# Two-layer network on one core: attention's sum of squares and the order of its rounding steps, and how far ahead the mixture's row numbers are copied

## Chip, cores and metric

One core of a Trainium2 chip (trn2). The metric is the device time of one execution in microseconds (us); the time of the kernel before is the median of three runs. Instruction times are from one profiled execution.

## What is computed

Two layers over x of 8 sequences of 512 tokens with 512 features (4096 tokens, 32 tiles of 128), everything in float32. Each layer modulates, mixes along the sequence, and adds a mixture of experts. The change touches two places of the second layer. The first is the front of its attention block; the second is the end of its mixture:

```python
h = _layernorm(x) * (1 + ca) + sa          # x = x2 below: x1 + gb * z of layer 0
# attention block: residual = h
g = rmsnorm(h) * attn_norm_w               # sum of squares of each row of h
q, k, v = g @ w_qkv.T                      # 32 heads of 16, rope on q and k
P = softmax(mask(q @ k.T / 4))             # causal, inside blocks of 128 tokens
r1 = h + (P @ v) @ w_o.T                   # the output sum
...
gates = the two largest of softmax(x @ router_w + router_b), made to sum to 1
out = x3 + gb * ((sum over e of gates_e * gelu(x @ expert_w[e] + b[e])) @ out_w + out_b)
```

Since the blocks of the mask have 128 tokens, each tile's attention stays inside the tile.

## The kernel before, in words

The kernel is one program of consecutive stages (modulation, state space, expert choice, attention, gated network, mixture), each a function with a block of its own; a stage begins when the one before has ended on all engines. Within a stage each of the five engines has its own instruction stream, written out by hand, and they meet only at semaphores. So an engine does its steps in exactly the order of its function, and a step that waits holds back everything behind it. SyncE (its queue is called SP in the profile) issues the plain loads and stores, GpSimd the indirect gathers.

**Attention (function `attention`, line 1165).** 32 tiles T, unrolled for the first and last eight, with a loop over pairs of batches (8 tiles) between them, which runs twice. Products are made in three passes of matmuls (`three_pass`, lines 777 to 779), from a high part, rounded on ScalarE, and a low part, subtracted on VectorE. Three PSUM banks `a_work` are used in turn, 15 uses a tile, of which use number u goes to bank u % 3. TensorE waits for `free` of a bank before it writes the next use. The uses of a tile are: q and k (0, 1), four late probabilities of the tile before (2 to 5), v (6), q and k turned (7, 8), g turned (9), the output product (10), and four early probabilities (11 to 14).

What each engine does for tile T, in order, as far as the change and the reasoning touch it:

- TensorE (`step`, line 1720): q and k of tile T+1; scores of groups 4 to 7; the late probabilities of T-1 turned; v of T+1; the weighing of T-1 (second half); q and k turned; g of T+2 turned (`turn_g`); output product of T-1 (`project_out`, waits for the context's low part); the early probabilities of T turned (the second of them goes to g's bank, so it waits for `g_low`); scores of groups 0 to 3 of T+1; the weighing of T, first half.
- ScalarE (`step`, line 1436): exponentials of groups 0 to 3 (`exps`, L1417, four instructions a group, each with a readback of its sum); copies of the four late turned probabilities of T-1 (`probs_turned`, L1425); exponentials of group 4; copy of v; context's high part (`ctx_high`, L1391); copies of q and k; exponentials of group 5; g's high part (`g_high`, L1386); four early copies; exponentials of groups 6 and 7; the sum of squares of tile T+3 (`sum_squares`, L1382).
- VectorE (line 1565): masks (`masked`, L1534) and minima (`least`, L1526) of groups 0 to 3, with inversions of the sums (`invert`, L1540) and rope of T+1 between them; masks and minima of groups 4 and 5; `make_g` (L1496); mask 6; the context's low part (`ctx_low`, L1505); mask 7; minima 6 and 7; inversion 4; `front` of tile T+3 (x2 in L1471, bn_stats in L1475, aggregate in L1479); the output sum (`finish`, L1545); inversion 5; g's low part of T+2 (`g_low`, L1501); `centre` of T+3 (L1486, then, after GpSimd's rstd, L1490, which makes h).
- GpSimd (line 1351): scalings of the probabilities by the inverse sums (`scale`, L1339), the two small steps of `rms_of` after group 0, rope's additions, and, behind the scaling of group 4, the two small steps of `rstd_of` for tile T+3 (L1317, L1319); then the scaling of group 5.
- SyncE: for each tile the store of the output sum of T-1, the loads of tile T+4, the store of x2 of T+3.

The sum of squares of a tile is needed by `rms_of`, after that by `make_g`.

**End of the mixture (function `mixture`, line 2314).** The experts' outputs of all 72 slot tiles lie sorted in DRAM. For each of the 32 token tiles T: VectorE copies the tile's two row numbers per token to `slots_now` (`slot_copy`, L2662, four buffers); GpSimd issues two gathers of 128 rows of 2 KB, into `m_x` and into a part of `ex_hi` (`gather`, L2526, four buffers); ScalarE weighs the first (`weigh_first`, L2567); VectorE adds the second (`combine`, L2668); TensorE turns the sum (L2758), ScalarE and VectorE split it (L2562, L2674), TensorE multiplies by out_w in 12 matmuls and adds the bias (L2767); VectorE finishes with two steps (L2680, L2684) and SyncE stores. The gather's conditions are these lines:

```python
pool.wait_ge(s["slot_now"], T + 1)
at_least(pool, s["combined"], T - 3)
```

Before the loop VectorE copies the row numbers of tiles 0 to 3, and does `combine` of tiles 0 and 1. In the loop, at tile T, it does the low part of T+1, `combine` of T+2, the row numbers of T+4, and `finish` of T-1. By the code, then, the row numbers of tile T+4 wait in VectorE's queue behind `combine` of tile T+2.

Of the kernel before, what the change touches and what calls it, by code (L numbers as in the profile page):

```python
# [10 lines left out]
ALU = mybir.AluOpType  # L11
ACT = mybir.ActivationFunctionType
# [6 lines left out]
TT = SEQ // P  # L19
# [31 lines left out]
def at_least(eng, sem, value):  # L51

    if isinstance(value, int) and value <= 0:
        return
    eng.wait_ge(sem, value)
# [1109 lines left out]
def attention(nc, d):  # L1165
# [209 lines left out]
    def _(act):  # L1375
        act.wait_ge(s["const_set"], 2)
        act.wait_ge(s["const_in"], 16 * 6)

        def sum_squares(F, tf):
            act.wait_ge(s["h_done"], F + 1)  # L1380
            at_least(act, s["ms_done"], F)
            nc.scalar.activation(square[:], h[:, tf], ACT.Square, accum_out=ssq[:]).then_inc(s["ssq_done"], 1)  # L1382

        def g_high(F):
            reads(act, F - 2, G)
            nc.scalar.copy(g_hi[:], work_ps[G % 3][:]).then_inc(s["g_hi_done"], 1)  # L1386
# [37 lines left out]
            at_least(act, s["pv_done"], T * 4 + n // 4 * 2)  # L1424
            nc.scalar.copy(probT[:, n % 4], work_ps[u % 3][:]).then_inc(free[u % 3], 1)  # L1425

        sum_squares(0, 0)
        sum_squares(1, 1)
        g_high(0)
        copy_v(0, 0)  # L1430
        copy_q(0)
        copy_k(0)
        g_high(1)
        sum_squares(2, 2)

        def step(T, t, b, edge):
            for n in range(4):
                exps(T, t, n)
            if edge != 0:
                for n in range(4, 8):  # L1440
                    probs_turned(T - 1, n)
            exps(T, t, 4)
            if edge != TILES - 1:
                copy_v(T + 1, (t + 1) % TT)
            if edge != 0:
                ctx_high(T - 1)
            if edge != TILES - 1:
                copy_q(T + 1)
                copy_k(T + 1)
            exps(T, t, 5)  # L1450
            if edge is None or edge < TILES - 2:
                g_high(T + 2)
            for n in range(4):
                probs_turned(T, n)
            exps(T, t, 6)
            exps(T, t, 7)
            if edge is None or edge < TILES - 3:
                sum_squares(T + 3, (t + 3) % TT)

        over_tiles(act, step)  # L1460
        for n in range(4, 8):
# [4 lines left out]
    def _(dve):  # L1466
        def front(F, tf, b):
            dve.wait_ge(s["x1_in"], (F + 1) * 16)
            dve.wait_ge(s["z_in"], (F + 1) * 16)
            at_least(dve, s["x2_stored"], (F - 1) * 16)  # L1470
            nc.vector.scalar_tensor_tensor(out=x2[:, tf % 2], in0=z[:, tf % 2], scalar=d["w_tok"][:, tf, bass.ds(b, 1)],  # L1471
                                           in1=x1[:, tf % 2], op0=ALU.mult, op1=ALU.add).then_inc(s["x2_done"], 1)
            dve.wait_ge(s["x2_done"], F + 1)
            at_least(dve, s["mv_done"], F)
            nc.vector.bn_stats(stats[:], x2[:, tf % 2]).then_inc(s["stats_done"], 1)  # L1475
            dve.wait_ge(s["stats_done"], F + 1)
            at_least(dve, s["centred"], F)
            hold(dve, s["pause"])
            nc.vector.bn_aggr(mv[:], stats[:]).then_inc(s["mv_done"], 1)  # L1479

        def centre(F, tf, b, par):
            dve.wait_ge(s["mv_done"], F + 1)
            dve.wait_ge(s["rep_in"], (b + 1) * 16)
            at_least(dve, s["r1_done"], F - 3)
            at_least(dve, s["g_done"], F - 3)
            nc.vector.scalar_tensor_tensor(out=h[:, tf], in0=x2[:, tf % 2], scalar=mv[:, 0:1], in1=rep[:, par, 1],  # L1486
                                           op0=ALU.subtract, op1=ALU.mult).then_inc(s["centred"], 1)
            dve.wait_ge(s["centred"], F + 1)
            dve.wait_ge(s["rstd_done"], F + 1)
            nc.vector.scalar_tensor_tensor(out=h[:, tf], in0=h[:, tf], scalar=small[:, 1:2], in1=rep[:, par, 0],  # L1490
                                           op0=ALU.mult, op1=ALU.add).then_inc(s["h_done"], 1)

        def make_g(F, tf):
            dve.wait_ge(s["rms_done"], F + 1)
# [55 lines left out]
        dve.wait_ge(s["const_in"], 16 * 6)  # L1550
        dve.wait_ge(s["const_set"], 2)
        front(0, 0, 0)
        centre(0, 0, 0, 0)
        make_g(0, 0)
        front(1, 1, 0)
        centre(1, 1, 0, 0)
        g_low(0)
        rope(0, 0, 0)
# [1 line left out]
        make_g(1, 1)  # L1560
        g_low(1)
        front(2, 2, 0)
        centre(2, 2, 0, 0)

        def batch(b, par, last):
            for t in range(TT):
# [32 lines left out]
                masked(T, t, 7)  # L1599
                least(T, t, 6)  # L1600
                least(T, t, 7)
                invert(T, t, 4)
                if edge is None or edge < TILES - 3:
                    front(*ahead)
                if edge != 0:
                    finish(T - 1, (t - 1) % TT)
                invert(T, t, 5)
                if edge is None or edge < TILES - 2:
                    g_low(T + 2)
                if edge is None or edge < TILES - 3:  # L1610
                    centre(*ahead, par ^ ((t + 3) // TT))

# [701 lines left out]
def mixture(nc, d):  # L2314
# [265 lines left out]
    def _(dve):  # L2580
# [105 lines left out]
        for T in range(4):  # L2686
# [9 lines left out]
        dve.wait_ge(s["ob_split"], 5)  # L2696
        nc.vector.scalar_tensor_tensor(out=ob_rows, in0=ob_low, scalar=ident[0:2, 1:2], in1=ob_first, op0=ALU.mult,
                                       op1=ALU.add).then_inc(s["ob_ready"], 1)
        combine(0, 0, 0)
        combine(1, 1, 0)  # L2700
        c_low(0, 0)

        def batch(b, par, last):
            for t in range(TT):
# [3 lines left out]
                    c_low(T + 1, (t + 1) % TT)  # L2708
                if edge is None or edge < TILES - 2:
                    combine(T + 2, (t + 2) % TT, b + (t + 2) // TT)  # L2710
                if edge is None or edge < TILES - 4:
                    slot_copy(T + 4, t)
                if edge != 0:
                    finish(T - 1, (t - 1) % TT, b + (t - 1) // TT, par ^ ((t - 1) // TT & 1))

# [159 lines left out]
```

## Time and profile before

| what | us |
|---|---|
| median of 3 runs | 3241.03 (3235.91 to 3242.24) |
| the profiled execution | 3241.25 |
| its span, first to last instruction | 3239.1 |
| TensorE busy | 2682.3 (83%) |
| VectorE busy | 2046.0 (63%) |
| ScalarE busy | 1648.9 (51%) |
| GpSimd busy | 1575.8 (49%) |
| mean granted TensorE clock | 0.921 of full |

Busy shares are means over stages with different limits, so they do not say what a stage waits for. In the rows below times count from the start of the span, an instruction's duration can overlap the next one's start by a tenth of a microsecond, and "[0.92 <-PE ...]" is idle time of the engine ahead of the instruction and what ended it. PE is TensorE, DVE VectorE, ACT ScalarE, POOL GpSimd, SP SyncE.

### The profile page before, as it was taken

What the parts mean: (1) busy time and instruction counts of PE and PEld (TensorE: products, weight loads), DVE (VectorE), ACT (ScalarE), POOL (GpSimd) and SP (SyncE); (2) the same over time, 40 slices, a digit from 0 to 9 for tenths busy, and PEclk for the clock granted to TensorE, in tenths of its full rate; (3) what the DMA queues carried; (4) which work ended last, traced back from release to release, by engine and by line L of the source; (5) the groups of instructions that cost most, each with busy time, mean ns of one, the idle gap of its engine ahead of it and who ended that gap; (6) DMA issues with size and microseconds to landing.
All of it is one profiled execution on the core that took longest, in us unless ns stands there. A gap on an engine that the chain in (4) does not pass through costs nothing. (4 is left out here: it accounts for less than half of the span.)

```text
span 3239.1 us, 58705 instructions
## 1 busy us (share of the span) xinstructions
PE 2682.3 (83%) x18432; PEld 2181.6 (67%) x18433; DVE 2046.0 (63%) x3347; ACT 1648.9 (51%) x4241; POOL 1575.8 (49%) x1459
## 2 busy tenths in 40 slices
PE   5388888888877925898888898699999998399877
PEld 1277777777765614777767776488888887278655
DVE  2389898898875465888878886344444444234445
ACT  0488777887853303888878888311111111133321
POOL 0289999999985623555545554211112122440143
PEclk9599999999998957999999999899999998699898
DMA  3212221122123311111111110321122221664465
GB/s 158 62 50 82 83 81 59 64 83 73 57 74 120 118 50 66 47 60 41 60 48 47 49 52 15 127 68 47 69 72 75 75 75 59 216 200 163 160 198 195
DMA packets 139010, 282.88 MB, mean 87 GB/s; under 512 B 19490, under 2 KB 21026, under 8 KB 137572
## 3 DMA queue, kind: packets, MB, share of 16 engines
q1 hardware_dynamic: 126484, 238.56, 21.9%
q0 software_dynamic: 12256, 40.90, 3.8%
q8 instruction: 147, 2.41, 0.3%
q14 instruction: 123, 1.01, 0.1%
HBM read 188.77 MB, written 90.64 MB: 86 GB/s over the span
## 5 line engine op out<-in xcount | busy, mean ns | idle before, releaser
L345 POOL TENSOR_TENSOR state_out<-state,c_row 128x512 f32<-128x512 f32 x512 | 656.1, 1314 | 66.6 <-DVE state L516 48.0
L516 DVE TENSOR_TENSOR_SCAN state<-decay,drive_ps 128x512 f32<-128x512 f32 x512 | 599.2, 1203 | 84.3 <-PE drive_ps L643 60.7
L1339 POOL TENSOR_TENSOR a_prob<-a_prob,a_inv 128x512 f32<-128x512 f32 x256 | 291.8, 1140 | 340.6 <-DVE a_inv L1540 339.7
L1417 ACT ACTIVATE a_prob<-a_prob,a_top 128x128 f32<-128x128 f32 x1024 | 397.3, 401 | 6.6 <-DVE a_top L1526 6.6
L430 ACT ACTIVATE decay<-delta,a_neg 128x512 f32<-128x512 f32 x512 | 355.1, 714 | 79.9 <-DVE state L516 79.3
L654 PE MATMUL y_ps<-ssm_ident,state_out 128*128 128x128 f32 x2048 | 318.6, 282 | 50.2 <-POOL state_out L345 39.6
L654 PEld LDWEIGHTS y_ps<-ssm_ident,state_out 128*128 128x128 f32 x2048 | 237.5, 144 | 109.8 <-POOL state_out L345 88.5
L424 ACT ACTIVATE u_times_b<-delta_xT,bT 128x512 f32<-128x512 f32 x320 | 227.9, 712 | 5.8 <-PE drive_ps L645 5.8
L2006 ACT CAST f_a_hi<-f_turned 128x512 fp32r<-128x512 f32 x64 | 34.4, 589 | 378.8 <-PE f_turned L2226 378.8
L645 PE MATMUL drive_ps<-ssm_ident,u_times_b 128*128 128x128 f32 x1280 | 202.1, 284 | 25.3 <-ACT u_times_b L424 13.3
L643 PE MATMUL drive_ps<-diag_b,delta_xT 128*128 128x128 f32 x1536 | 205.6, 278 | 5.9 <-DVE state L516 4.7
L1417 ACT ACTIVATION_READ_ACCUMULATOR a_prob<-a_prob,a_top 128x1 f32 x1024 | 204.3, 200 | 0.0
L1641 PE MATMUL a_work<-a_ident,a_prob 128*128 128x128 f32 x1024 | 139.6, 280 | 76.9 <-DVE a_g_lo L1501 52.1
L643 PEld LDWEIGHTS drive_ps<-diag_b,delta_xT 128*128 128x128 f32 x1536 | 188.2, 193 | 9.2 <-DVE state L516 7.7
L1534 DVE TENSOR_TENSOR a_prob<-a_mask,a_score 128x512 f32<-128x512 f32 x256 | 167.4, 674 | 37.1 <-PE a_score L1678 31.1
L1641 PEld LDWEIGHTS a_work<-a_ident,a_prob 128*128 128x128 f32 x1024 | 114.1, 143 | 99.4 <-issue 53.0
L645 PEld LDWEIGHTS drive_ps<-ssm_ident,u_times_b 128*128 128x128 f32 x1280 | 155.0, 147 | 35.1 <-DVE state L516 15.5
L1425 ACT COPY a_probT<-a_work 128x512 f32<-128x512 f32 x256 | 133.7, 589 | 80.8 <-PE a_work L1641 80.7
L777 PE MATMUL a_work<-w_qkv_hi,a_g_lo 128*128 128x512 f32 x384 | 161.5, 421 | 13.5 <-PEq L1628 8.9
L2526 POOL DMA_INDIRECT m_x<-scratch_sorted_y,m_slots x32 | 40.6, 1267 | 262.2 <-DMA scratch_sorted_y<-m_y 184.3
L1526 DVE TENSOR_REDUCE a_top<-a_prob 128x4 f32<-128x512 f32 x256 | 167.3, 674 | 0.0
L778 PE MATMUL a_work<-w_qkv_lo,a_g_hi 128*128 128x512 f32 x384 | 155.2, 404 | 1.3 <-issue 1.3
(341 smaller groups left out, 6733.4 us busy)
## 6 DMA issues: line engine op xcount, KB each, us to landing
c_row<-scratch_c_rows SPq DMA_DIRECT2D x128, 256.0 KB, 3.2
m_x<-scratch_sorted_h SPq DMA_DIRECT2D x72, 256.0 KB, 2.6
scratch_sorted_y<-m_y SPq DMA_DIRECT2D x72, 256.0 KB, 2.1
wmod_sb<-in_L_wmod SPq DMA_DIRECT2D x2, 6144.0 KB, 24.7
x_in<-in_x_rows SPq DMA_DIRECT2D x8, 1024.0 KB, 5.9
x_res<-in_x_rows SPq DMA_DIRECT2D x8, 1024.0 KB, 6.5
scratch_x<-x_res SPq DMA_DIRECT2D x8, 1024.0 KB, 5.5
b_x<-scratch_x SPq DMA_DIRECT2D x8, 1024.0 KB, 7.4
```

The costliest lines, as they stand in the source:

```text
L345: nc.gpsimd.tensor_tensor(out_n[:, i % RING], state[:, i % RING], c_row[:, n % 4], ALU.mult).then_inc(s["out_done"], 1)
L424: nc.scalar.mul(u_times_b[:, k % 2, tt], uT[:, par, tt], bT[:, par, tt, n:n + 1]).then_inc(s["scaled_done"], 1)
L430: nc.scalar.activation(decay[:, i % RING], delta[:, par, j], ACT.Exp, scale=a_neg[:, j, n:n + 1]).then_inc(s["decay_done"], 1)
L516: nc.vector.tensor_tensor_scan(state[:, slot], decay[:, slot], drive_ps[bank_of(i)][:], 0.0, ALU.mult, ALU.add).then_inc(s["scan_done"], 1)
L643: last = nc.tensor.matmul(out, uT[:, par, t, cols], diag[:, DIAGONAL.index(n) % 3, t], start=True, stop=True)
L645: last = nc.tensor.transpose(out, u_times_b[:, SCALED.index(n) % 2, t, cols], ident[:])
L654: last = nc.tensor.matmul(y_ps[t][:, j * P:(j + 1) * P], out_n[:, i % RING, t * P:(t + 1) * P], ident[:], start=(i == 0), stop=(i >= UN - ...
L1339: nc.gpsimd.tensor_tensor(prob[:, i], prob[:, i], inv[:, i].rearrange("p (a k) -> p a k", k=1).broadcast_to([P, 4, P]), ALU.mult).then_inc ...
L1417: last = nc.scalar.activation(prob[:, i, k], prob[:, i, k], ACT.Exp, scale=-1.0, bias=top[:, i, k:k + 1], accum_out=sums[:, i, k:k + 1])
L1526: nc.vector.tensor_reduce(top[:, i], prob[:, i], AX.X, ALU.min).then_inc(s["top_done"], 1)
L1534: nc.vector.tensor_tensor(prob[:, place(t, n)], mask[:].rearrange("p (a k) -> p a k", a=1).broadcast_to([P, 4, P]), score_ps[n % 4][:], AL ...
L1641: last = nc.tensor.transpose(out[:, j], src[:, j * P:(j + 1) * P], ident[:])
```

## The change

In attention: the sum of squares is made by VectorE behind `centre`, as one scalar_tensor_tensor (h * 1.0 * h) with accumulation, no longer by ScalarE. `front` is split: x2 stays where it was, the statistics form `statistics`. VectorE's `g_low` moves from behind inversion 5 to ahead of inversion 4, `finish` stands ahead of the statistics, and ScalarE's `g_high` ahead of the exponentials of group 5. In the mixture, the row numbers of tiles 4 and 5 are copied in the prologue behind the first two `combine`s, and the loop copies those of T+6, behind `combine` of T+2.

```diff
--- before.py
+++ after.py
@@ -1376,11 +1376,6 @@
         act.wait_ge(s["const_set"], 2)
         act.wait_ge(s["const_in"], 16 * 6)
 
-        def sum_squares(F, tf):
-            act.wait_ge(s["h_done"], F + 1)
-            at_least(act, s["ms_done"], F)
-            nc.scalar.activation(square[:], h[:, tf], ACT.Square, accum_out=ssq[:]).then_inc(s["ssq_done"], 1)
-
         def g_high(F):
             reads(act, F - 2, G)
             nc.scalar.copy(g_hi[:], work_ps[G % 3][:]).then_inc(s["g_hi_done"], 1)
@@ -1424,14 +1419,11 @@
             at_least(act, s["pv_done"], T * 4 + n // 4 * 2)
             nc.scalar.copy(probT[:, n % 4], work_ps[u % 3][:]).then_inc(free[u % 3], 1)
 
-        sum_squares(0, 0)
-        sum_squares(1, 1)
         g_high(0)
         copy_v(0, 0)
         copy_q(0)
         copy_k(0)
         g_high(1)
-        sum_squares(2, 2)
 
         def step(T, t, b, edge):
             for n in range(4):
@@ -1447,15 +1439,13 @@
             if edge != TILES - 1:
                 copy_q(T + 1)
                 copy_k(T + 1)
-            exps(T, t, 5)
             if edge is None or edge < TILES - 2:
                 g_high(T + 2)
+            exps(T, t, 5)
             for n in range(4):
                 probs_turned(T, n)
             exps(T, t, 6)
             exps(T, t, 7)
-            if edge is None or edge < TILES - 3:
-                sum_squares(T + 3, (t + 3) % TT)
 
         over_tiles(act, step)
         for n in range(4, 8):
@@ -1470,6 +1460,8 @@
             at_least(dve, s["x2_stored"], (F - 1) * 16)
             nc.vector.scalar_tensor_tensor(out=x2[:, tf % 2], in0=z[:, tf % 2], scalar=d["w_tok"][:, tf, bass.ds(b, 1)],
                                            in1=x1[:, tf % 2], op0=ALU.mult, op1=ALU.add).then_inc(s["x2_done"], 1)
+
+        def statistics(F, tf):
             dve.wait_ge(s["x2_done"], F + 1)
             at_least(dve, s["mv_done"], F)
             nc.vector.bn_stats(stats[:], x2[:, tf % 2]).then_inc(s["stats_done"], 1)
@@ -1489,6 +1481,10 @@
             dve.wait_ge(s["rstd_done"], F + 1)
             nc.vector.scalar_tensor_tensor(out=h[:, tf], in0=h[:, tf], scalar=small[:, 1:2], in1=rep[:, par, 0],
                                            op0=ALU.mult, op1=ALU.add).then_inc(s["h_done"], 1)
+            dve.wait_ge(s["h_done"], F + 1)
+            at_least(dve, s["ms_done"], F)
+            nc.vector.scalar_tensor_tensor(out=square[:], in0=h[:, tf], scalar=1.0, in1=h[:, tf], op0=ALU.mult, op1=ALU.mult,
+                                           accum_out=ssq[:]).then_inc(s["ssq_done"], 1)
 
         def make_g(F, tf):
             dve.wait_ge(s["rms_done"], F + 1)
@@ -1550,9 +1546,11 @@
         dve.wait_ge(s["const_in"], 16 * 6)
         dve.wait_ge(s["const_set"], 2)
         front(0, 0, 0)
+        statistics(0, 0)
         centre(0, 0, 0, 0)
         make_g(0, 0)
         front(1, 1, 0)
+        statistics(1, 1)
         centre(1, 1, 0, 0)
         g_low(0)
         rope(0, 0, 0)
@@ -1560,6 +1558,7 @@
         make_g(1, 1)
         g_low(1)
         front(2, 2, 0)
+        statistics(2, 2)
         centre(2, 2, 0, 0)
 
         def batch(b, par, last):
@@ -1599,14 +1598,16 @@
                 masked(T, t, 7)
                 least(T, t, 6)
                 least(T, t, 7)
+                if edge is None or edge < TILES - 2:
+                    g_low(T + 2)
                 invert(T, t, 4)
                 if edge is None or edge < TILES - 3:
                     front(*ahead)
                 if edge != 0:
                     finish(T - 1, (t - 1) % TT)
+                if edge is None or edge < TILES - 3:
+                    statistics(*ahead[:2])
                 invert(T, t, 5)
-                if edge is None or edge < TILES - 2:
-                    g_low(T + 2)
                 if edge is None or edge < TILES - 3:
                     centre(*ahead, par ^ ((t + 3) // TT))
 
@@ -2696,8 +2697,9 @@
         dve.wait_ge(s["ob_split"], 5)
         nc.vector.scalar_tensor_tensor(out=ob_rows, in0=ob_low, scalar=ident[0:2, 1:2], in1=ob_first, op0=ALU.mult,
                                        op1=ALU.add).then_inc(s["ob_ready"], 1)
-        combine(0, 0, 0)
-        combine(1, 1, 0)
+        for T in range(2):
+            combine(T, T, 0)
+            slot_copy(T + 4, T)
         c_low(0, 0)
 
         def batch(b, par, last):
@@ -2708,8 +2710,8 @@
                     c_low(T + 1, (t + 1) % TT)
                 if edge is None or edge < TILES - 2:
                     combine(T + 2, (t + 2) % TT, b + (t + 2) // TT)
-                if edge is None or edge < TILES - 4:
-                    slot_copy(T + 4, t)
+                if edge is None or edge < TILES - 6:
+                    slot_copy(T + 6, (t + 2) % TT)
                 if edge != 0:
                     finish(T - 1, (t - 1) % TT, b + (t - 1) // TT, par ^ ((t - 1) // TT & 1))
```

## Rows read from the trace of the kernel before

**Rows 1.** Windows: the stages; busy us, TensorE clock, DMA share, GB/s at the end.

```profile
1400.00:1950.00 550.00, 489.28 (x5016) 392.44 (x5020) 446.65 (x887) 464.98 (x1849) 298.00 (x319) 0.99 0.15 51
3056.00:3239.00 183.00, 136.28 (x544) 99.40 (x544) 89.11 (x162) 39.14 (x64) 73.62 (x64) 0.87 0.61 197
```

**Rows 2.** Timeline, VectorE, one attention tile: start us, duration us, what, [idle before].

```profile
1513.57 0.69 DVE L1505 TENSOR_TENSOR a_ctx_lo<-a_ctx_ps,a_ctx_hi 128x512 fp32r<-128x512 f32 x1 [2.42 <-ACT a_ctx_hi L1391]
...
1516.80 0.69 DVE L1475 BATCH_NORM_STATS2 a_stats<-a_x 128x6 f32<-128x512 f32 x1
1517.68 0.18 DVE L1479 BATCH_NORM_AGGREGATE a_mv<-a_stats 128x2 f32<-128x6 f32 x1 [0.18 <-DVE a_stats L1475]
1517.88 0.69 DVE L1545 TENSOR_TENSOR a_r<-a_work,a_h 128x512 f32<-128x512 f32 x1
...
1518.82 0.66 DVE L1501 TENSOR_TENSOR a_g_lo<-a_work,a_g_hi 128x512 fp32r<-128x512 f32 x1
...
1522.28 1.28 DVE L1534 TENSOR_TENSOR a_prob<-a_mask,a_score 128x512 f32<-128x512 f32 x2 [0.92 <-PE a_score L1678]
1523.48 0.68 DVE L1526 TENSOR_REDUCE a_top<-a_prob 128x4 f32<-128x512 f32 x1
```

**Rows 3.** Timeline, ScalarE, the same tile.

```profile
1501.52 0.40 ACT L1417 ACTIVATE a_prob<-a_prob,a_top 128x128 f32<-128x128 f32 x1
...
1507.68 2.02 ACT L1425 COPY a_probT<-a_work 128x512 f32<-128x512 f32 x4
...
1524.76 0.63 ACT L1382 ACTIVATE a_square<-a_h 128x512 f32<-128x512 f32 x1
...
1525.37 0.40 ACT L1417 ACTIVATE a_prob<-a_prob,a_top 128x128 f32<-128x128 f32 x1
```

**Rows 4.** Timeline, TensorE, the same tile.

```profile
1508.40 0.63 PE L1641 MATMUL a_work<-a_ident,a_prob 128*128 128x128 f32 x4 [0.73 <-ACT a_probT L1425]
...
1517.19 0.60 PE L1641 MATMUL a_work<-a_ident,a_prob 128*128 128x128 f32 x4
1519.54 1.53 PE L1641 MATMUL a_work<-a_ident,a_prob 128*128 128x128 f32 x12 [1.74 <-DVE a_g_lo L1501]
```

**Rows 5.** Timeline, TensorE, the mixture's first combined tiles.

```profile
3073.70 0.66 PE L2758 MATMUL m_turn<-m_ident,m_comb 128*128 128x128 f32 x4
...
3081.24 0.66 PE L2758 MATMUL m_turn<-m_ident,m_comb 128*128 128x128 f32 x4
```

**Rows 6.** The combined tile m_comb: ns min/median/max, first and last start us.

```profile
L2758 PE MATMUL m_turn<-m_ident,m_comb x128: 272/273/476, 3065.3 to 3226.2; 128*128 128x128 f32 x128
```

**Rows 7.** The chain that ended last, two tiles of it: start us, us, what.

```profile
3131.01 0.74 DVE m_comb L2668
...
3134.43 5.94 DMA ex_hi<-scratch_sorted_y,m_slots
...
3142.32 0.74 DVE m_comb L2668
```

**Rows 8.** Waits in the mixture's last part: us in total, times, longest.

```profile
POOL m_x L2526 <- DVE m_slots L2662: 74.9, 21, 7.1
```

**Rows 9.** Timeline, GpSimd, the tile of rows 2 to 4.

```profile
1518.98 1.04 POOL L1339 TENSOR_TENSOR a_prob<-a_prob,a_inv 128x512 f32<-128x512 f32 x1
```

**Rows 10.** Groups by line, VectorE, whole span: busy us, mean ns, idle before.

```profile
L1486 DVE SCALAR_TENSOR_TENSOR a_h<-a_x,a_mv,a_rep 128x512 f32<-128x512 f32 x32 | 36.2, 1131 | 0.1
...
L1490 DVE SCALAR_TENSOR_TENSOR a_h<-a_h,a_small,a_rep 128x512 f32<-128x512 f32 x32 | 24.7, 772 | 3.5 <-POOL a_small L1319 2.5
...
L1048 DVE DVE_READ_ACCUMULATOR b_junk<-b_by_e,b_cand 128x1 f32 x30 | 2.5, 83 | 0.0
```

**Rows 11.** Timeline, TensorE, at attention's loop back edge.

```profile
1647.06 0.79 PE L777 MATMUL a_work<-w_qkv_hi,a_g_lo 128*128 128x512 f32 x1 [4.60 <-issue]
...
1650.99 0.63 PE L779 MATMUL a_work<-w_qkv_hi,a_g_hi 128*128 128x512 f32 x1
1651.42 0.63 PE L777 MATMUL a_work<-w_qkv_hi,a_g_lo 128*128 128x512 f32 x1
```

## The prediction

> **What bounds the kernel now.** I read the stages first [rows 1]: the attention stage (32 tiles; here a stretch of 550 us) and the last part of the mixture (gather, combine, project; 32 tiles in 183 us). No engine is full in either, so both must be chains of waits, and I looked for the loop that sets the pace of each.
>
> **Attention, one tile.** Follow the loop through three engines, each read in order of time [rows 2 to 4]. The period is what lies between the first exponentials of two tiles on ScalarE: 1501.52 to 1525.37, so 23.85 us. ScalarE starts to copy the turned late probabilities at 1507.68. TensorE, whose fourth late turn needs that bank, resumes at 1508.40 and does v and the weighing, ScalarE rounds the context, and VectorE starts its low part at 1513.57: 5.89 us. VectorE then does a mask, minima, statistics and the output sum, and only at 1518.82 the low part of g: 5.25. TensorE stands idle for 1.74 us for exactly that, since the second early turn goes into g's bank, and goes on at 1519.54: 0.72. ScalarE copies three turned banks, does two groups of exponentials and the square at 1524.76, and begins the next tile at 1525.37: 5.83. From there to the next late copy it is 1507.68 - 1501.52 = 6.16. The sum, 5.89 + 5.25 + 0.72 + 5.83 + 6.16 = 23.85, is the period: this loop is the pace. VectorE has slack in it, 2.42 us before the context's low part and 0.92 before the next mask.
>
> **Mixture's end.** The transposes of tiles 2 and 4 begin at 3073.70 and 3081.24, so 3.77 us a tile [rows 5]: their rows had been fetched in advance, and this is TensorE's own pace at full clock. The last transposes (tile 31) start at about 3226.0 [rows 6], so the other 27 tiles take (3226.0 - 3081.24) / 27 = 5.36 us each. The chain that ended last says why [rows 7]: a combine at 3131.01, a gather that lands in 5.94 us, the combine two tiles on at 3142.32: 11.31 us for two tiles. GpSimd stands 74.9 us waiting for row numbers [rows 8] that VectorE copies only after the combine of tile T+2, though the buffer was free after the combine of tile T.
>
> **The change in attention.** (a) The square leaves ScalarE: 0.61 us of its queue (1524.76 to 1525.37). (b) g's high part comes ahead of the sixth exponentials. It need not wait there: TensorE turns g ahead of the output product, which ends at 1517.19, some 2.8 us after it began. The sixth exponentials end 0.5 us later, and the first early copy behind them waits for TensorE's turn of 1517.19 in any case. (c) g's low part comes right behind the last minimum, about 2.4 us after the context's low part instead of 5.25, and ends at 3.0; TensorE wants it at 4.1 (0.46 behind the turn of 1517.19), so its 1.74 us of idleness goes. (d) The output sum comes ahead of the statistics. (e) VectorE gets the sum of squares.
>
> ScalarE alone would now allow 23.85 - 1.74 - 0.61 = 21.5 us. Late next is VectorE, whose way to the next mask grows. Counted from the context's low part at 0, with 0.6 us for each step of 128x512 as between the rows: that step, a mask and two minima until 2.4, g's low part until 3.0, an inversion and x2 until 3.7. The output sum needs the output product, which ends 3.8 after 0 (1517.19, and its last matmul draining), so it starts at 3.9; it takes 0.85 with its wait (1517.88 to the inversion just ahead of 1518.82): 4.8. bn_stats 0.69 and a wait of 0.19: 5.65. From the aggregate's start to the scaling behind GpSimd's two small steps it is 1518.98 - 1517.68 = 1.30 [rows 9]: 6.95. An inversion and the first centring step lie beside those. The second centring step starts now together with GpSimd's scaling of a group. What such an overlap costs is shown by the first centring step, L1486, which has it today: 1131 ns in the mean against 772 of L1490, its like [rows 10]. I take 1.2, so 8.2. Then the sum of squares: nothing of this form is in the trace. From below its price is the plain form's 0.75, also with two sources in SBUF; from above twice that (a pass for each source) and a readback. I take 0.75 plus the readback of 0.08 [rows 10], near the plain form, as that is its nearest row: 9.03. So the mask comes at 9.03 instead of 8.71, without the 0.92 us of slack. The first minimum starts 1.20 later and takes 0.7, the exponentials start at 10.95, and 10.95 + 6.16 + 5.89 = 23.0. That is 0.87 us less per tile; times 30 tiles, **-26 us**. Bounds: without a slowed centring step -1.3 per tile, so -39; with a square of 1.58 us -0.1 per tile, so -3.
>
> The Trainium skill (Vector Engine (DVE) Microarchitecture Reference, Points that are easy to get wrong) has a rule against this: such an instruction "with two non-bf16 SBUF sources halves throughput", as no port is left for the accumulator. By that the square would take some 1.5 us and the attention would gain next to nothing. The plain ones here show no halving; no row has one that accumulates.
>
> Queues that are passed: on SyncE the x2 signal comes 0.6 us later and the output sum's earlier or equal, both with a tile's time to spare; GpSimd's scaling of the fifth group comes 0.6 us later and is wanted half a tile on. No DMA is added. The stall at the loop's back edge (4.60 us on TensorE [rows 11]) stays.
>
> **The change in the mixture.** Row numbers of tile T+6 are copied right after combine T+2, whose buffer they use, so the same loop of 11.31 us spans four tiles instead of two: 2.83 a tile. It bounds no longer. Work per tile in the stretch [rows 1]: VectorE 89.11 / 32 = 2.8, GpSimd 73.62 / 32 = 2.3, DMA 0.61 x 183 / 32 = 3.5 us at full share, TensorE 3.77. So TensorE is next, with DMA at 93% close behind. Landings will take longer, but even 11 us would do with four tiles in flight. I take 4.0 us, between 3.77 and 4.6 (DMA engines that reach three quarters of their full share): 27 x (5.36 - 4.0) = **-37 us**, bounds -43 and -20. Two more copies in the prologue cost nothing: GpSimd is still issuing the first gathers.
>
> **Sum.** The profiled execution took 3241.25 us, level with the median of 3241.03. 3241.2 - 26 - 37 = **3178 us**. All bounds together: -82 to -23, so 3159 to 3218.
>
> **The rivals.**
> 1. VectorE takes over attention entirely: the square needs 1.58 us. Attention gives 3, total 3241 - 3 - 37 = 3201. For: the sum above has spent VectorE's slack. Against: plain forms run at 0.75. The skill's rule above is this case. 14%.
> 2. DMA takes over the mixture's end: the gathers in flight double, and the share of 0.61 is a mean. At 4.6 us a tile, 3241 - 26 - 20 = 3195. Against: by the code the first four tiles' gathers go out together today, too, and TensorE kept 3.77 on them. 13%.
> 3. Slower: TensorE's clock falls in attention. After 4.60 us of idleness a matmul's pitch is 0.43 us (1650.99 to 1651.42) [rows 11], the 1.2 GHz level, against about 0.23 at full clock. TensorE has 21.4 us of work (23.85 - 1.74 - 0.73 [rows 4]), so its idleness, now in two pieces, becomes one of 1.6 us ahead of the fourth late turn. If that drops the clock, 12 matmuls of v (12 x 0.2) and the weighing (1 us) behind it are on the loop: 3.4 us a tile, 102 in all, 3178 + 102 = 3280. It decides against the change from 63 / 30 = 2.1 us a tile on. Against: idle pieces of 1.74 us leave the clock at 0.99 [rows 1]. 4%.
> 4. The edits do not do what they say: the mixture's tiles wait for something else (x3 loads behind stores on SyncE) and keep 5.36 us, and rival 1 holds as well: 3241 - 3 = 3238. 4%.
>
> **Chances.** My forecast has 65%. A measurement of this kernel can tell about 0.2% (6.5 us) from no change. Faster: 65 + 14 + 13 = 92%; same 4% (rival 4); slower 4% (rival 3). The range of 3156 to 3208 takes in both parts at their best and rivals 1 and 2; they hold at once only rarely.
>
> **What would show it.** In attention: TensorE waits no more for a_g_lo; ScalarE waits for a_top before the first exponentials; no 0.92 us before the mask; 23.0 us a tile; the square at 0.75 or at 1.5 us; L1490 at about 1.2 us. In the mixture: GpSimd's waits for m_slots nearly gone, transposes 3.8 to 4.1 us apart, DMA share above 0.75. Wrong if an attention tile takes above 23.6 us, or if the end of the mixture shrinks by less than 20 us.

## The result, and the profile after

The changed kernel takes 3200.12 us (median of 4 runs, 3198.09 to 3203.22) where the kernel before takes 3238.99 in the runs beside it: a ratio of 0.9881, 95% interval 0.9864 to 0.9898, so 39 us less. The forecast was 63 less, inside its range. In the two profiled executions the span falls by 42 us. The mixture gave what was forecast, 36 us; the attention stage gave about 4 instead of 26 (its first x2 starts 1.6 us earlier in the profile, the next stage's first step 5.2). None of these 4 comes from the pace of the tiles: 27 intervals between the context's low parts, the loop's edge and the last three tiles left out, take 644.8 us in the changed kernel and 643.3 before. The one interval at the loop's edge is shorter (30.0 instead of 32.5), and so are the first and last tiles.

**The mixture's end.** First the tile of the combined sums in the changed kernel (ns min/median/max, first and last start), then two stages by windows (columns as in [rows 1]), then waits (us in total, times, longest):

```profile
L2760 PE MATMUL m_turn<-m_ident,m_comb x128: 272/273/473, 3060.2 to 3185.0; 128*128 128x128 f32 x128
```

```profile
3050.00:3197.00 147.00, 123.80 (x544) 89.56 (x544) 87.91 (x162) 38.85 (x64) 66.61 (x64) 0.94 0.77 245
1400.00:1950.00 550.00, 506.07 (x4975) 398.66 (x4974) 470.51 (x935) 455.68 (x1797) 306.52 (x319) 0.97 0.14 49
```

```profile
POOL m_x L2527 <- DVE m_slots L2663: 40.4, 26, 2.6
DVE m_y L2685 <- DMA out_dram<-m_y: 21.9, 15, 2.2
...
ACT m_x L2568 <- DMA ex_hi<-scratch_sorted_y,m_slots: 13.3, 4, 8.5
```

From the first to the last transpose it is 124.7 us now and was 160.7 [rows 6]. GpSimd's waiting for row numbers is down from 74.9 [rows 8] to 40.4 us in pieces of at most 2.6, none of which anybody waits for: ScalarE meets only four late gathers, in the first four tiles. TensorE's tiles stand 3.77 us apart from the third to the sixteenth, as in [rows 5], then mostly 3.8 to 4.8; the mean from the fifth tile on is 4.0, the forecast's number. What is late in the slow half is VectorE's last step, which waits 21.9 us in all for earlier stores; the DMA share is 0.77 (0.61 before).

**Attention.** VectorE in one tile of the changed kernel, from the context's low part to the next mask and the next context's low part (start us, duration us, what, idle before):

```profile
1509.21 0.69 DVE L1501 TENSOR_TENSOR a_ctx_lo<-a_ctx_ps,a_ctx_hi 128x512 fp32r<-128x512 f32 x1 [1.21 <-ACT a_ctx_hi L1386]
...
1514.91 0.18 DVE L1471 BATCH_NORM_AGGREGATE a_mv<-a_stats 128x2 f32<-128x6 f32 x1 [0.19 <-DVE a_stats L1467]
...
1515.14 0.75 DVE L1478 SCALAR_TENSOR_TENSOR a_h<-a_x,a_mv,a_rep 128x512 f32<-128x512 f32 x1
1516.73 1.45 DVE L1482 SCALAR_TENSOR_TENSOR a_h<-a_h,a_small,a_rep 128x512 f32<-128x512 f32 x1 [0.84 <-POOL a_small L1319]
1518.21 0.69 DVE L1486 SCALAR_TENSOR_TENSOR a_square<-a_h 128x512 f32<-128x512 f32 x1
1518.83 0.09 DVE L1486 DVE_READ_ACCUMULATOR a_square<-a_h 128x1 f32 x1
1518.83 1.28 DVE L1530 TENSOR_TENSOR a_prob<-a_mask,a_score 128x512 f32<-128x512 f32 x2
...
1534.12 0.69 DVE L1501 TENSOR_TENSOR a_ctx_lo<-a_ctx_ps,a_ctx_hi 128x512 fp32r<-128x512 f32 x1 [2.56 <-ACT a_ctx_hi L1386]
```

The way from the context's low part to the mask takes 1518.83 - 1509.21 = 9.62 us, 8.71 before [rows 2], 9.03 by the forecast. GpSimd beside it:

```profile
1515.29 0.69 POOL L1317 TENSOR_SCALAR a_small<-a_mv 128x1 f32<-128x1 f32 x1 [1.38 <-DVE a_mv L1471]
1516.06 0.57 POOL L1319 TENSOR_TENSOR a_small<-a_small,a_minus_half 128x1 f32<-128x1 f32 x1
1516.59 1.04 POOL L1339 TENSOR_TENSOR a_prob<-a_prob,a_inv 128x512 f32<-128x512 f32 x1
```

Two things show here. The first small step of the rstd takes 0.69 us; it starts 0.15 us behind VectorE's first centring step, which reads two tensors of SBUF. The second centring step starts 0.14 us behind GpSimd's scaling and takes 1.45 us. In both cases, and in the others compared in these traces, the instruction that starts second is the slow one, on either engine, where the two overlap, both read SBUF and VectorE's has two sources there. The sum of squares itself is cheap:

```profile
L1486 DVE SCALAR_TENSOR_TENSOR a_square<-a_h x32: 691/692/695, 1230.2 to 1955.6; 128x512 f32<-128x512 f32 x32
L1486 DVE DVE_READ_ACCUMULATOR a_square<-a_h x32: 80/82/85, 1230.8 to 1956.2; 128x1 f32 x32
```

ScalarE and TensorE in the same tile:

```profile
1520.74 0.40 ACT L1412 ACTIVATE a_prob<-a_prob,a_top 128x128 f32<-128x128 f32 x1 [1.92 <-DVE a_top L1522]
...
1526.93 1.53 ACT L1420 COPY a_probT<-a_work 128x512 f32<-128x512 f32 x3
```

```profile
1525.25 0.66 PE L1642 MATMUL a_work<-a_ident,a_prob 128*128 128x128 f32 x4 [0.57 <-DVEq L1517]
1526.95 1.77 PE L1642 MATMUL a_work<-a_ident,a_prob 128*128 128x128 f32 x8 [1.05 <-POOL a_prob L1339]
1528.37 0.77 PE L777 MATMUL a_work<-w_qkv_hi,a_g_lo 128*128 128x512 f32 x1
```

ScalarE starts the exponentials 1.91 us behind the mask, copies the late probabilities 6.19 later, and VectorE's next low part is at 1534.12, 7.19 us behind: 9.62 + 1.91 + 6.19 + 7.19 = 24.91 us. In most tiles the last term is about 5.9 and the same loop closes in 23.4 to 23.7 us (mean 23.52; 23.82 before). In 7 of the 27 intervals it takes 24.8 to 25.1, as here. The reason is TensorE's clock; its next rows, closer up:

```profile
1529.37 0.63 PE L779 MATMUL a_work<-w_qkv_hi,a_g_hi 128*128 128x512 f32 x1
1529.80 0.63 PE L777 MATMUL a_work<-w_qkv_hi,a_g_lo 128*128 128x512 f32 x1
...
1530.86 0.39 PE L777 MATMUL a_work<-w_qkv_hi,a_g_lo 128*128 128x512 f32 x1
1531.09 0.40 PE L778 MATMUL a_work<-w_qkv_lo,a_g_hi 128*128 128x512 f32 x1
```

Ahead of these TensorE waited 0.57 and 1.05 us, for the second and the third late turn. After that a matmul's pitch is 0.43 us (1529.37 to 1529.80), then 0.23 (1530.86 to 1531.09): the 1.2 GHz level, then 2.4. That is the clock of [rows 11], and it lies on the loop. The granted clock over the stretch is 0.97, against 0.99 in [rows 1]. The second wait's releaser is given here as GpSimd's scaling. But that scaling belongs to the next tile's groups; what ended 0.21 us earlier is VectorE's rope of k, which lay in the bank that the third late turn writes, and in earlier tiles the trace names the rope's own release, L1517, for both waits. The kernel before ran its first three late turns without a wait. One row of the changed kernel, then one of the kernel before:

```profile
1431.39 1.81 PE L1642 MATMUL a_work<-a_ident,a_prob 128*128 128x128 f32 x8 [0.96 <-DVEq L1517]
```

```profile
1506.15 1.53 PE L1641 MATMUL a_work<-a_ident,a_prob 128*128 128x128 f32 x12
```

### The profile page after: what moved, and what is told of

It reads as the page before. It is cut to its first block and busy times, and to the rows that moved or that the text cites. A ratio compares the mean times of both kernels' runs of the same rounds, so it can differ in the third digit from the quotient of the medians.

```text
span 3197.0 us, 58697 instructions
## 1 busy us (share of the span) xinstructions
PE 2687.2 (84%) x18432; PEld 2178.5 (68%) x18433; DVE 2074.6 (65%) x3411; ACT 1634.1 (51%) x4177; POOL 1580.7 (49%) x1459
## 3 DMA queue, kind: packets, MB, share of 16 engines
q1 hardware_dynamic: 126484, 238.56, 22.2%
q14 instruction: 128, 1.05, 0.1%
## 5 line engine op out<-in xcount | busy, mean ns | idle before, releaser
L1642 PE MATMUL a_work<-a_ident,a_prob 128*128 128x128 f32 x1024 | 153.1, 286 | 54.3 <-POOL a_prob L1339 25.2
L1412 ACT ACTIVATION_READ_ACCUMULATOR a_prob<-a_prob,a_top 128x1 f32 x1024 | 196.7, 192 | 0.0
L779 PE MATMUL a_work<-w_qkv_hi,a_g_hi 128*128 128x512 f32 x384 | 157.3, 410 | 0.0
L1930 POOL TENSOR_SCALAR f_small<-f_ssq 128x1 f32<-128x1 f32 x32 | 10.4, 324 | 296.0 <-ACT f_square L1986 296.0
```

The source lines that it names most:

```text
L1412: last = nc.scalar.activation(prob[:, i, k], prob[:, i, k], ACT.Exp, scale=-1.0, bias=top[:, i, k:k + 1], accum_out=sums[:, i, k:k + 1])
L1642: last = nc.tensor.transpose(out[:, j], src[:, j * P:(j + 1) * P], ident[:])
```

## The experiments

All ratios are to the kernel before on the same chip, from five rounds, with 95% intervals. The changed kernel stands at 0.9881. "So many us below" is worked out from these ratios; where two changed kernels are compared, some 7 us either way are left open.

### The two parts alone

The mixture's part alone (`mixture` as changed, `attention` as before):

```diff
-        combine(0, 0, 0)
-        combine(1, 1, 0)
+        for T in range(2):
+            combine(T, T, 0)
+            slot_copy(T + 4, T)
...
-                if edge is None or edge < TILES - 4:
-                    slot_copy(T + 4, t)
+                if edge is None or edge < TILES - 6:
+                    slot_copy(T + 6, (t + 2) % TT)
```

> The kernel before with the mixture part of the change alone. Theory: nearly the whole gain is here, since the first transposes of the combined tiles start 160.7 us before the last ones in the kernel before and 124.7 us in the changed one: 36 us below the kernel before, some 3 to 5 us above the changed kernel. Rival: the attention part gave about half as forecast and the mixture's shortening is partly noise: less than 25 us below the kernel before.

Measured: 3207.71 us, ratio 0.9912 (0.9897 to 0.9927), 28 us below the kernel before. Its transposes span 128.4 us in the profile, 32 less than before. That is between theory and rival in size (36 and below 25), nearer the rival's bound than expected, but seven tenths of the whole gain are here.

The attention part alone (`attention` as changed, `mixture` as before), whose edits are those of the diff:

```diff
-                if edge is None or edge < TILES - 2:
-                    g_low(T + 2)
...
+                if edge is None or edge < TILES - 3:
+                    statistics(*ahead[:2])
```

> The kernel before with the attention part alone. Theory: VectorE's way from the context's low part to the next mask is now 9.6 us instead of the 8.7 of before, a tile takes 23.45 us, and tiles in which TensorE's clock falls take 24.9: some 4 us below the kernel before, with 6 to 9 such tiles. Rival: the falls come from the other stage's code and are absent here: 12 us or more below.

Measured: 3232.85 us, ratio 0.9993 (0.9983 to 1.0004): no difference that can be told, and the theory's 4 us lie inside the interval. The intervals between tiles are 23.4 to 23.7 us with nine of 24.8 to 25.1 among the 27, two more than in the changed kernel's profile. The clock falls come with the attention part, so the rival is out. The two parts alone give 28 and 2 us, both together 39; the gap of some 8 us is about what the intervals leave open, and it is not explained further.

### What VectorE's way is worth: the square back on ScalarE

```diff
-            nc.vector.scalar_tensor_tensor(out=square[:], in0=h[:, tf], scalar=1.0, in1=h[:, tf], op0=ALU.mult, op1=ALU.mult,
-                                           accum_out=ssq[:]).then_inc(s["ssq_done"], 1)
...
             exps(T, t, 7)
+            if edge is None or edge < TILES - 3:
+                sum_squares(T + 3, (t + 3) % TT)
```

> The changed kernel with the sum of squares on ScalarE again, behind the exponentials of group 7. Theory: the way from the context's low part to the next mask sets the tile, and the square has 0.62 us of it; ScalarE with 0.61 us more has 1.9 us of idleness to put it in: a tile of 22.8 to 22.9 us, some 18 us below the changed kernel, and up to 10 more if TensorE's clock no longer falls. Rival: the loop is closed by ScalarE or by the rope waits of TensorE and not by VectorE: within 5 us of the changed kernel.

Measured: 3175.56 us, ratio 0.9822 (0.9808 to 0.9835), 19 us below the changed kernel. The tiles take 22.7 to 22.9 us, no tile is slow, and after the first tiles the clock falls only at the loop's back edge. In the profiles the 27 intervals take 30 us less than in the changed kernel: 0.74 us a tile for the square, and some 10 us for the seven clock falls. So these 19 us are not the square's price alone. The mask now follows the second centring step directly (VectorE):

```profile
1508.91 1.45 DVE L1492 SCALAR_TENSOR_TENSOR a_h<-a_h,a_small,a_rep 128x512 f32<-128x512 f32 x1 [0.83 <-POOL a_small L1319]
1510.29 1.27 DVE L1536 TENSOR_TENSOR a_prob<-a_mask,a_score 128x512 f32<-128x512 f32 x2
```

So the edit that moved the square off ScalarE cost time inside this change: the loop had left ScalarE.

### What the overlap with GpSimd is worth

```diff
-                if edge is None or edge < TILES - 3:
-                    statistics(*ahead[:2])
                 invert(T, t, 5)
+                if edge is None or edge < TILES - 3:
+                    statistics(*ahead[:2])
...
             scale(T, t, 4)
+            scale(T, t, 5)
             if edge is None or edge < TILES - 3:
                 rstd_of(T + 3)
-            scale(T, t, 5)
```

> The changed kernel with inversion 5 on VectorE ahead of the statistics and GpSimd's scaling of group 5 ahead of rstd, so that the scaling no longer runs beside the second centring step. Theory: that step of 1.45 us falls to 0.75, the next mask comes 0.7 us earlier, a tile takes 22.75 us: some 20 us below the changed kernel, or 30 if the clock falls go too. Rival: the second centring step is long because its operand comes late from GpSimd, not because of what runs beside it: it stays at 1.4 us and the time within 3 us of the changed kernel.

Measured: 3178.73 us, ratio 0.9828 (0.9814 to 0.9841), 17 us below the changed kernel, 22.8 to 23.0 us a tile, and no clock falls in them (with the seven falls, the 27 intervals take 28 us less). VectorE, then GpSimd, in one tile:

```profile
1504.92 0.69 DVE L1501 TENSOR_TENSOR a_ctx_lo<-a_ctx_ps,a_ctx_hi 128x512 fp32r<-128x512 f32 x1 [1.23 <-ACT a_ctx_hi L1386]
...
1510.87 0.75 DVE L1478 SCALAR_TENSOR_TENSOR a_h<-a_x,a_mv,a_rep 128x512 f32<-128x512 f32 x1
1512.45 0.75 DVE L1482 SCALAR_TENSOR_TENSOR a_h<-a_h,a_small,a_rep 128x512 f32<-128x512 f32 x1 [0.83 <-POOL a_small L1319]
...
1513.86 1.28 DVE L1530 TENSOR_TENSOR a_prob<-a_mask,a_score 128x512 f32<-128x512 f32 x2
```

```profile
1509.93 1.04 POOL L1339 TENSOR_TENSOR a_prob<-a_prob,a_inv 128x512 f32<-128x512 f32 x1 [0.31 <-DVE a_inv L1536]
1511.05 0.65 POOL L1317 TENSOR_SCALAR a_small<-a_mv 128x1 f32<-128x1 f32 x1
```

The second centring step takes 0.75 us instead of 1.45 and still waits for GpSimd; the way to the mask is 1513.86 - 1504.92 = 8.94. The rival is out: what ran beside the step made it long. The scaling now runs beside bn_stats, at 1.04 us, without harm to either. GpSimd's first small step is still long (0.65), beside the first centring step.

This run says something of the clock too. But for two tiles, TensorE no longer waits for the second late turn, and still waits for the third, as long as in the changed kernel (TensorE, one tile):

```profile
1519.72 1.21 PE L1642 MATMUL a_work<-a_ident,a_prob 128*128 128x128 f32 x8
1521.98 1.31 PE L1642 MATMUL a_work<-a_ident,a_prob 128*128 128x128 f32 x8 [1.04 <-POOL a_prob L1339]
```

The wait for the third late turn alone, then, was not followed by a fall in this kernel. Whether the two waits together are what it takes was not tried by itself.

### The order of the output sum and the statistics

```diff
-                if edge != 0:
-                    finish(T - 1, (t - 1) % TT)
                 if edge is None or edge < TILES - 3:
                     statistics(*ahead[:2])
+                if edge != 0:
+                    finish(T - 1, (t - 1) % TT)
```

> The changed kernel with the output sum behind the statistics again, as in the kernel before; all else as changed. Theory: moving the output sum ahead put 1.0 us in front of bn_stats on VectorE, and by that in front of GpSimd's rstd, for which the second centring step waits; undone, the next mask comes about 8.6 us behind the context's low part instead of 9.6, a tile takes 22.4 to 22.6 us, no clock falls are left: some 30 us below the changed kernel. Rival: an order of steps on one engine that is busy throughout does not matter: within 5 us of the changed kernel.

Measured: 3177.26 us, ratio 0.9808 (0.9793 to 0.9823), 24 us below the changed kernel, 22.6 to 23.1 us a tile, no clock falls. Faster, as the theory said, but by less than its 30; the way to the mask is 8.81 us where it had 8.6. GpSimd's first small step now runs ahead of the first centring step:

```profile
1508.13 0.22 POOL L1317 TENSOR_SCALAR a_small<-a_mv 128x1 f32<-128x1 f32 x1 [0.39 <-DVE a_mv L1471]
```

> The same with the sum of squares on ScalarE as well, so that of the attention part only the moves of g's high and low part are left. Theory: VectorE's way is then about 8.0 us and ScalarE sets the pace with 22.1 us a tile (21.5 and 0.6 for the square): some 40 us below the changed kernel. Rival: the square on VectorE was worth its price, since ScalarE is the full engine now: slower than the kernel with the statistics first and the square on VectorE.

(The edits are the last two but one together: the square on ScalarE, the output sum behind the statistics.) Measured: 3187.16 us, ratio 0.9841 (0.9827 to 0.9855), 13 us below the changed kernel and 11 above the last one. The theory said 22.1 us a tile; it is 23.0 to 23.3, slower than with the square on VectorE. So the theory fell and the rival's outcome came. The trace shows why, TensorE first, then VectorE:

```profile
1510.30 1.04 PE L1648 MATMUL a_work<-a_ident,a_prob 128*128 128x128 f32 x8
1512.49 1.06 PE L1648 MATMUL a_work<-a_ident,a_prob 128*128 128x128 f32 x8 [1.16 <-DVEq L1550]
```

```profile
1506.69 0.69 DVE L1507 TENSOR_TENSOR a_ctx_lo<-a_ctx_ps,a_ctx_hi 128x512 fp32r<-128x512 f32 x1 [2.14 <-ACT a_ctx_hi L1391]
...
1511.60 0.69 DVE L1547 TENSOR_TENSOR a_r<-a_work,a_h 128x512 f32<-128x512 f32 x1
...
1529.86 0.69 DVE L1507 TENSOR_TENSOR a_ctx_lo<-a_ctx_ps,a_ctx_hi 128x512 fp32r<-128x512 f32 x1 [2.35 <-ACT a_ctx_hi L1391]
```

TensorE stands 1.16 us ahead of the third early turn, until VectorE's output sum of 1511.60 is done: that turn writes the bank from which the output sum reads the product. Neither my forecast nor the theory here had this wait. The loop is then: 1506.69 to the output sum at 1511.60, 0.89 to TensorE at 1512.49, ScalarE's copies, exponentials, square and again exponentials, and so to 1529.86, 23.17 us. ScalarE is on it again, so 0.6 us of square costs its full length. The output sum ahead of the statistics does two things, then: it frees TensorE early, and it makes the statistics late.

### The square alone, in the old order

The kernel before with nothing changed but the square's engine:

```diff
-            if edge is None or edge < TILES - 3:
-                sum_squares(T + 3, (t + 3) % TT)
...
+            nc.vector.scalar_tensor_tensor(out=square[:], in0=h[:, tf], scalar=1.0, in1=h[:, tf], op0=ALU.mult, op1=ALU.mult,
+                                           accum_out=ssq[:]).then_inc(s["ssq_done"], 1)
```

> The kernel before with the sum of squares on VectorE alone; no other step is moved and the mixture is as before. Theory: in the old order the loop goes through ScalarE, and VectorE has 0.92 us of slack before the mask for the 0.62 of the square: a tile loses 0.61 us of ScalarE, 23.24 instead of 23.85, some 18 us below the kernel before. Rival: the square on VectorE costs what ScalarE saves, whatever the order: within 5 us of the kernel before.

Measured: 3217.60 us, ratio 0.9942 (0.9929 to 0.9954), 19 us below the kernel before, 23.1 to 23.3 us a tile. VectorE, two tiles:

```profile
1510.83 0.69 DVE L1499 TENSOR_TENSOR a_ctx_lo<-a_ctx_ps,a_ctx_hi 128x512 fp32r<-128x512 f32 x1 [1.78 <-ACT a_ctx_hi L1386]
...
1534.06 0.69 DVE L1499 TENSOR_TENSOR a_ctx_lo<-a_ctx_ps,a_ctx_hi 128x512 fp32r<-128x512 f32 x1 [1.78 <-ACT a_ctx_hi L1386]
```

The same edit gives 19 us here and costs 19 in the changed kernel. That the two numbers are equal is chance, since the cost has the clock falls in it; a tile gains 0.6 us here and loses 0.74 there. The opposite signs are the plainest evidence for which engine the loop goes through in each.

### Both repairs together

The square on ScalarE, and inversion 5 and the scaling of group 5 ahead of the rstd; the output sum stays ahead of the statistics.

> The changed kernel with the square on ScalarE and inversion 5 and GpSimd's scaling of group 5 ahead of the statistics' rstd. The output sum stays ahead of the statistics, since its bank is the one that TensorE's third early turn wants (1.15 us of waiting where it came later). Theory: VectorE's way falls from 9.6 us to 9.6 - 0.6 - 0.7 = 8.3, ScalarE's loop is 22.2 us, and both close at about 22.2 us a tile: some 17 us below the two kernels with one of these edits. Rival: the two edits remove the same time, and the late turns that wait for VectorE's ropes take over: no more than 5 us below them.

Measured: 3158.61 us, ratio 0.9763 (0.9748 to 0.9778), 38 us below the changed kernel and 77 below the kernel before; the best of this study. VectorE, with the period to be read between the masks:

```profile
1506.80 1.28 DVE L1536 TENSOR_TENSOR a_prob<-a_mask,a_score 128x512 f32<-128x512 f32 x2
...
1520.77 0.69 DVE L1507 TENSOR_TENSOR a_ctx_lo<-a_ctx_ps,a_ctx_hi 128x512 fp32r<-128x512 f32 x1 [1.24 <-ACT a_ctx_hi L1391]
...
1528.31 0.75 DVE L1492 SCALAR_TENSOR_TENSOR a_h<-a_h,a_small,a_rep 128x512 f32<-128x512 f32 x1 [0.84 <-POOL a_small L1319]
1528.98 1.28 DVE L1536 TENSOR_TENSOR a_prob<-a_mask,a_score 128x512 f32<-128x512 f32 x2
```

1528.98 - 1506.80 = 22.18 us, the expected 22.2. The way to the mask is 8.21. The rival asked for no more than 5 us; it was 19 and 21.

### Why the mixture's second half is slow

A semaphore for each output buffer:

```diff
-            at_least(sp, s["stored"], T * 16)
+            at_least(sp, s[f"stored{t % 2}"], (b * 2 + t // 2) * 16)
```

> The changed kernel with a semaphore for each of the two output buffers, so that a store of the mixture waits for the store before the last and no longer for the last one. Theory: the tiles of the second half take 4.0 to 4.8 us because stores run one after another at about 4.2 us each; freed, they go at TensorE's 3.77: 5 to 7 us below the changed kernel. Rival: the DMA engines are full at a share of 0.8 to 0.9, and stores in pairs only take longer each: within 2 us of the changed kernel.

Measured: 3200.81 us, ratio 0.9886 (0.9870 to 0.9902): the same as the changed kernel. VectorE waits as before for stores:

```profile
DVE m_y L2686 <- DMA out_dram<-m_y: 25.4, 18, 2.7
```

So it was not the serial order of the stores. Then the bytes, with the stores of the last stage cut to 128 of 512 columns:

```diff
-            sp.dma_start(out_dram[T], y[:, t % 2]).then_inc(s["stored"], 16)
+            sp.dma_start(out_dram[T][:, 0:DM // 4], y[:, t % 2, 0:DM // 4]).then_inc(s["stored"], 16)
```

> The changed kernel with the last stores of the mixture cut to the first 128 of 512 columns, so the rest of the output is left unwritten and a sixth of the stretch's bytes are gone. Theory: the tiles of the second half take 4.0 to 4.8 us since the DMA engines are nearly full (share 0.8 to 0.9 there), and VectorE's last step waits for stores that come slowly for that reason: they go back to 3.77 us, 6 to 8 us below the changed kernel. Rival: the slow tiles come from the order on SyncE's queue, of loads behind stores, whatever their size: within 2 us of the changed kernel.

Measured: 3196.84 us, ratio 0.9876 (0.9860 to 0.9892). The total can't be told from the changed kernel's, so the 6 to 8 us are not confirmed in the time. The pace is: in the profile all tiles from the third on stand 3.76 to 3.78 us apart, and the windows and the waits are

```profile
3050.00:3197.00 147.00, 126.28 (x555) 91.93 (x553) 91.05 (x168) 40.51 (x67) 68.02 (x64) 0.93 0.69 206
```

```profile
DVE m_y L2685 <- DMA out_dram<-m_y: 5.4, 10, 1.2
```

5.4 us of waiting for stores against 21.9, at a DMA share of 0.69. With fewer bytes TensorE's pace holds to the end, so what slows the second half is the load that the stores put on the DMA engines. The transposes:

```profile
L2760 PE MATMUL m_turn<-m_ident,m_comb x128: 272/273/473, 3065.7 to 3184.4; 128*128 128x128 f32 x128
```

They start 5.5 us later than in the changed kernel's profile, for a reason ahead of the stretch, and that hides the 6 us gained in it (118.5 from the first to the last start, after 124.7).

## Why the forecast was right in sign and range, and where a step failed

- **The loop of attention before** was read rightly: the square alone gave the 0.6 us per tile that the loop through ScalarE predicts (23.1 to 23.3 for 23.85 - 0.61).
- **The term that was mis-sized is VectorE's way of 9.03 us**, which is 9.5 to 9.6. Three pieces of it were mis-sized. The rstd came 1.82 us behind the aggregate instead of 1.30, as GpSimd's first small step ran beside the first centring step; I had called that step hidden "beside those" and gave it no effect on GpSimd. The second centring step took 1.48 instead of 1.2. The square took 0.62 to the next start instead of 0.83. The sum is +0.5 to +0.6 us a tile. A tile without a clock fall takes 23.52 us in the mean, not 23.0, and over 30 tiles that is some 15 of the 22 us that were missing.
- **The step that failed is TensorE's waiting, and with it the clock.** The forecast gathered TensorE's idleness in one piece of 1.6 us ahead of the fourth late turn, and put rival 3 at 4%, because such a piece did not differ from today's. The runs showed two pieces instead, ahead of the second and the third late turn, for the banks that VectorE's ropes read; the kernel before had no wait there, and VectorE runs later against TensorE now. Rival 3 then happened in part: in 7 of the 27 intervals, at 1.4 us each, some 10 us. The condition "one idle piece as long as today's" was the wrong one to look at. What exactly makes the clock fall was not tried.
- **The prediction's own sign of being wrong came up.** It named an attention tile above 23.6 us; the mean is 23.88, with the clock falls in it. The two losses make some 25 us, more than the 22 missing, since the loop's edge and the first and last tiles gave back a few us that the forecast did not count. The total stayed inside the range because the range allowed for 3 us from attention, by rival 1, whose cause did not come. That the measured 3200 us lies next to that rival's 3201 is luck.
- **Rival 1** (the square at half rate) did not happen. In the Trainium skill, Vector Engine (DVE) Microarchitecture Reference, Points that are easy to get wrong, the rule of two non-bf16 SBUF sources halving throughput would make the square about 1.5 us (an estimate, twice the plain form's 0.75); the trace disagrees for this instruction, 0.69 us and 0.08 for the readback. The measurement decides.
- **The mixture** went as forecast in the changed kernel: 27 tiles at 4.0 us, TensorE's 3.77 as the floor, the DMA engines next. Alone it gave 28 us rather than 37 (27 tiles at 4.15 in its profile). Rival 2 was right in kind, in the second half only.
- **Not seen at all:** the output sum's place matters for TensorE. The forecast priced edit (d) only as 1.1 us in front of the statistics.

## What to carry to other kernels

Before moving work off a full engine, ask which engine the loop goes through after the other edits of the same change: the same move gave 19 us in one order and cost 19 in the other. When a step is moved, list what it frees as well as what it needs; a read of a PSUM bank is a release for TensorE. And look at what runs beside each two-input step on VectorE and GpSimd: reordering one scaling was worth 17 us, the clock falls that went with it included.

## What the runs showed of the hardware

- The slowing between VectorE and GpSimd goes both ways and, in the cases seen here, hits the later starter: a step of 128x1 on GpSimd takes 0.65 to 0.69 us beside a two-input step on VectorE and 0.22 without (the first small step with the statistics first, as in the kernel before), and VectorE's takes 1.45 beside a scaling and 0.75 without.
- An accumulating scalar_tensor_tensor with both sources in SBUF took 0.69 us, less than the 0.75 of the plain form with another tensor as second source; its two sources were the same tile here.
- TensorE's clock fell after waits of 0.57 and 1.05 us for two late turns of one tile, in some tiles and not in others with nearly the same waits (0.37 to 0.65 and 0.95 to 1.07 us). 1.74 us in one piece and 0.73 in another in every tile of the kernel before left it at full, and so did a wait of about 1.0 us alone with the scaling ahead of the rstd.
